# The last chunk's normalised x1 and combine products turned by TensorE in fp32 instead of by DMA, with a new order of the end

## The chip, the cores and the metric

One NeuronCore of a Trainium2 chip runs the whole kernel. The metric is the device time of one execution in microseconds. Each number below is from three runs of the kernel before, or from one profiled execution of it.

## The reference

The kernel computes a transformer block with adaptive normalisation on x of shape (2, 1024, 512). A modulation `mod = (silu(c) @ wmod)` gives shift, scale and gate for both halves. The first half is a layernorm, a convolution of three taps that yields q, k and v of 128 columns each, their projection to 16 heads of 64, causal softmax attention inside blocks of 128 rows, and two projections back to 512; the result is gated and added to x. This sum is called x1. The second half is

```
h     = layernorm(x1) * (1 + cb) + sb
base  = h @ base_w.T + base_b
res   = h @ A.T                       # 64 columns
probs = softmax(h @ router_w.T)       # 16 experts, the two best are kept and normalised
delta = einsum(combine, res, B)       # sum over experts and 64 columns
x     = x1 + gate * (base + 0.5 * delta)
```

For TensorE, `delta` is a product of the 1024 numbers combine[e] * res[r] of a row (the combine products, G in the kernel) with B laid out as 1024 x 512.

## The kernel before, in words

**Tiling.** The 2048 rows are cut into 8 chunks of 256 rows, a chunk into two blocks of 128. All products are made in fp16 with every operand split into a high half and a low half; one product is three passes (high-high, high-low, low-high) that accumulate in PSUM in fp32. The helper `passes` (lines 1028 to 1031) issues them, so most matmuls carry line 1030.

**The order of the work.** A long string `SCHEDULE` lists stages by hand as name:chunk:number. Each engine walks through the same list and issues its own part of every stage; an engine's queue is thus in the order of the list, and waits between engines are semaphores. A step placed early in the list can hold up later steps on its engine if its operands are late. `c:j:n` stands for n matmuls of the convolution, so that these can be laid in pieces between other stages.

**The stages of the second half**, in the order in which a chunk passes through them:
- `wo`, `pr`: the two projections of the attention; VectorE adds `pr` to x (line 941).
- `l2a`: VectorE's statistics (lines 949, 952), then GpSimd's inverse root in six small steps per call (lines 534 to 539). `l2b`: VectorE writes the normalised x1, `xn2` (line 963).
- `hs2`: ScalarE copies xn2 to fp16 (line 735), VectorE (in the last chunk, line 991) or GpSimd (line 585) makes the low half, and SP starts a DMA transpose of each block to `h2` (line 455).
- `lr`: logits and res on TensorE. `ro`, `rw`: the router on VectorE and ScalarE, ending in `cmb` (line 1004); in the last chunk it runs block by block.
- `G`: GpSimd multiplies cmb and res into 1024 columns of fp32 (line 614). `gh`: ScalarE and VectorE split G (lines 758 and 1013; for the very last block 754 and 1011), and SP starts a DMA transpose to `gT` (line 478).
- `fb`: 12 matmuls of h2 with the base weights. `fl`: 24 matmuls of gT with B into the same PSUM bank. VectorE then multiplies by the gate (line 1020), GpSimd adds to x1 (line 620; VectorE at line 1024 for the very last block), SP stores.
- `gbb`: GpSimd adds the gated bias to x1 (line 591).

Names of the form fl:6:0 below are stage, chunk and block. Chunks 0 to 6 share stages with later chunks' convolution and attention as filling; the end of chunk 7 has only the second halves of chunks 6 and 7 left. The tail of TensorE's list before is: fl:5:0, v:7:3, lr:6:0, pv:7:2, fl:5:1, pv:7:3, wo:7:0, pr:7:0, pr:7:1, fb:6:0, fb:6:1, fl:6:0, lr:7:0, lr:7:1, fb:7:0, fb:7:1, fl:6:1, fl:7:0, fl:7:1.

**Buffers.** W is one PSUM bank, so a `pv` or `wo` waits until VectorE has copied the one before it out (line 930). Three banks C turn round among `c`, `qk`, `v`, `ht`, `pr` and `lr`. The chunks' own x is turned by TensorE already: `ht` transposes it in fp32 against an identity (line 1058), and `hs` splits it from PSUM (ScalarE line 648, VectorE line 817).

Of the kernel before, what the change touches and what calls it, by code (L numbers as in the profile page):

```python
# [42 lines left out]
def bass_adaln_block(nc, x, cw_in, pw_in, wo_in, pj_in, bsw_in, btw_in, ar_in, small_in, pb_in, bb_in, wmod_in,  # L43
# [11 lines left out]
    STEPS = TAPS * DC * 3  # L55
    HALF = NC // 2
# [18 lines left out]
        e:1:3 xr:0:0 xr:1:0 l2a:0:0 pv:1:0 hs:4:0 hs:4:1 ht:4:0 m:2:0 ht:4:1 ph:1:2 s:2:0 nz:1:3 v:2:2 qk:2:7 v:2:3
        pv:1:1 e:2:0 l2b:0:0 qk:2:3 halo:4:0 qk:2:2 lb:0:1 s:2:1 hs2:0:0 v:2:0 ph:1:3 c:3:9 gbb:0:0 m:2:1 qk:2:6
        pv:1:2 sp:0:10 e:2:1 nz:2:0 na:5:0 c:3:54 pv:1:3 lr:0:0 ph:2:0 nb:5:0 c:3:9 ro:0:0 s:2:2 rw:0:0 wo:1:0 G:0:0
        m:2:2 qk:3:5 qk:3:0 fb:0:0 pr:1:0 pr:1:1 nz:2:1 nz:2:2 l2a:1:0 e:2:2 qk:3:4 m:2:3 ra:0:0 ph:2:1 qk:3:1
        gh:0:0 e:2:3 l2b:1:0 s:2:3 ra:0:1 nz:2:3 fb:0:1 v:2:1 c:3:27 pv:2:0 c:3:9 hs:5:0 m:3:0 sp:0:11 ht:5:0 ph:2:2
        s:3:0 qk:3:3 hs2:1:0 qk:3:2 fl:0:0 e:3:0 pv:2:1 ra:0:2 qk:3:6 G:0:1 qk:3:7 halo:5:0 m:3:1 sp:0:12 ht:5:1  # L80
        s:3:1 c:4:9 ph:2:3 hs:5:1 v:3:0 pv:2:2 gh:0:1 e:3:1 c:4:9 nz:3:0 c:4:18 fb:1:0 sp:0:13 ph:3:0 c:4:36 nz:3:1
        lr:1:0 s:3:2 ro:1:0 rw:1:0 m:3:2 gbb:1:0 pv:2:3 v:3:2 G:1:0 qk:4:0 v:3:3 fl:0:1 e:3:2 qk:4:1 qk:4:4 gh:1:0
        rb:0:0 G:1:1 na:6:0 nz:3:2 s:3:3 wo:2:0 v:3:1 ph:3:1 qk:4:5 c:4:9 xr:2:0 m:3:3 pv:3:0 nb:6:0 e:3:3 halo:6:0
        c:4:27 pr:2:0 fb:1:1 s:4:0 pr:2:1 nz:3:3 m:4:0 qk:4:7 ht:6:0 ph:3:2 gh:1:1 l2a:2:0 hs:6:0 e:4:0 v:4:0 fl:1:0
        qk:4:6 ph:3:3 s:4:1 l2b:2:0 m:4:1 pv:3:1 hs2:2:0 c:5:9 nz:4:0 c:5:27 qk:4:2 qk:4:3 na:7:0 fl:1:1 nz:4:1
        ra:0:3 e:4:1 qk:5:1 pv:3:2 lr:2:0 ph:4:0 rb:1:0 v:4:2 ro:2:0 m:4:2 rw:2:0 xr:3:0 v:4:1 e:4:2 nb:7:0 c:5:18
        s:4:2 G:2:0 c:5:45 v:4:3 ph:4:1 c:5:9 qk:5:4 nz:4:2 pv:3:3 s:4:3 v:5:2 ht:6:1 ht:7:0 halo:7:0 m:4:3 hs:6:1
        hs:7:0 wo:3:0 G:2:1 v:5:3 qk:5:7 qk:5:5 fb:2:1 gh:2:0 pr:3:0 pr:3:1 fb:2:0 e:4:3 l2a:3:0 v:5:1 qk:5:0 ph:4:2
        qk:5:3 pv:4:0 qk:5:2 gh:2:1 c:6:9 m:5:0 hs2:3:0 c:6:18 l2b:3:0 nz:4:3 s:5:0 e:5:0 ph:4:3 c:6:9 gbb:2:0
        gbb:3:0 c:6:36 pv:4:1 qk:5:6 m:5:1 fl:2:0 nz:5:0 s:5:1 nz:5:1 e:5:1 pv:4:2 fl:2:1 lr:3:0 s:5:2 ht:7:1 ph:5:0  # L90
        hs:7:1 ra:0:4 ro:3:0 m:5:2 e:5:2 rw:3:0 rb:2:0 qk:6:4 pv:4:3 sp:0:14 fb:3:1 fb:3:0 qk:6:0 G:3:0 qk:6:1
        ph:5:1 s:5:3 nz:5:2 xr:4:0 m:5:3 v:5:0 wo:4:0 gh:3:0 G:3:1 qk:6:5 e:5:3 c:6:36 pv:5:0 pr:4:0 pr:4:1 ph:5:2
        m:6:0 sp:0:15 gh:3:1 nz:5:3 qk:6:6 nz:6:0 ra:0:5 s:6:0 qk:6:2 e:6:0 pv:5:1 fl:3:0 ph:5:3 m:6:1 l2a:4:0
        gbb:4:0 s:6:1 c:7:9 qk:6:3 pv:5:2 c:7:18 l2b:4:0 e:6:1 c:7:9 qk:6:7 sp:0:16 ph:6:0 fl:3:1 pv:5:3 m:6:2 s:6:2
        hs2:4:0 qk:7:1 e:6:2 nz:6:1 v:6:2 v:6:0 wo:5:0 rb:3:0 c:7:9 ph:6:1 c:7:27 xr:5:0 lr:4:0 nz:6:2 xr:6:0 v:6:3
        ro:4:0 s:6:3 pr:5:0 pr:5:1 m:6:3 rw:4:0 qk:7:4 l2a:5:0 ph:6:2 G:4:0 qk:7:5 qk:7:2 fb:4:1 e:6:3 pv:6:0 qk:7:0
        fb:4:0 nz:6:3 G:4:1 v:6:1 qk:7:7 gh:4:0 m:7:0 pv:6:1 ph:6:3 l2b:5:0 nz:7:0 s:7:0 qk:7:6 e:7:0 hs2:5:0 qk:7:3
        m:7:1 c:7:36 pv:6:2 s:7:1 gh:4:1 ph:7:0 fl:4:0 e:7:1 pv:6:3 lr:5:0 nz:7:1 ro:5:0 rw:5:0 wo:6:0 s:7:2 m:7:2
        ph:7:1 G:5:0 pr:6:0 pr:6:1 e:7:2 nz:7:2 l2a:6:0 v:7:0 fl:4:1 s:7:3 gh:5:0 m:7:3 l2b:6:0 ph:7:2 e:7:3 G:5:1
        hs2:6:0 fb:5:1 fb:5:0 nz:7:3 v:7:2 pv:7:0 gh:5:1 gbb:5:0 v:7:1 pv:7:1 ph:7:3 fl:5:0 v:7:3 lr:6:0 xr:7:0  # L100
        ro:6:0 rw:6:0 G:6:0 pv:7:2 fl:5:1 G:6:1 pv:7:3 gh:6:0 gbb:6:0 wo:7:0 pr:7:0 pr:7:1 l2a:7:0 l2a:7:1 fb:6:0
        l2b:7:0 l2b:7:1 hs2:7:0 fb:6:1 hs2:7:1 gh:6:1 fl:6:0 lr:7:0 ro:7:0 lr:7:1 fb:7:0 fb:7:1 ro:7:1 rw:7:0 rw:7:1
        G:7:0 gbb:7:0 G:7:1 gh:7:0 gh:7:1 fl:6:1 fl:7:0 fl:7:1
# [939 lines left out]


# [280 lines left out]
```

## Time and profile before

| | us |
|---|---|
| median of 3 runs | 454.57 |
| lowest, highest run | 453.10, 457.18 |
| span of the profiled execution, first to last instruction | 452.4 |
| the profiled execution's own time | not listed; it lies above its span |
| TensorE matmuls busy | 430.0 (95%) |
| VectorE busy | 346.8 (77%) |
| ScalarE busy | 300.7 (66%) |
| GpSimd busy | 237.1 (52%) |

Times in the profile count from the first instruction. PE is TensorE's matmuls, PEld its weight loads, DVE VectorE, ACT ScalarE, POOL GpSimd, SP the queue that issues the DMAs. A matmul's shown duration includes the time in which its result drains while the next one already runs, so durations of neighbours overlap and the distance of starts is the price in the queue. A bracket at a row's end gives the idle time of the engine before it, and what ended that.

### The profile page before, as it was taken

The numbers are of one execution on the slowest core, as the hardware profiler recorded it, in microseconds if no ns is written. First come the engines' busy times: TensorE is split into PE (matmuls) and PEld (weight loads), VectorE is DVE, ScalarE is ACT, GpSimd is POOL, SyncE is SP. The second block draws the span as 40 slices with busy tenths as digits, with TensorE's granted clock in tenths as the row PEclk, the third lists the DMA queues.
The fourth block names the chain that finished last, engine by engine and source line by source line (L and its number), as shares of the span: only waits on it lengthen the run. The fifth ranks groups of instructions, "written<-read, shape, count | busy, mean of one in ns | idle before, by whom it ended". The sixth has DMA issues, their size and how long they took to land.

```text
span 452.4 us, 11387 instructions
## 1 busy us (share of the span) xinstructions
PE 430.0 (95%) x4284; PEld 285.9 (63%) x4284; DVE 346.8 (77%) x695; ACT 300.7 (66%) x976; POOL 237.1 (52%) x301
## 2 busy tenths in 40 slices
...
PEclk9899999999999999999999999999999999999999
...
GB/s 315 406 400 181 109 172 141 49 92 51 120 116 117 62 146 195 139 125 46 134 154 127 98 100 89 140 147 129 91 164 48 99 166 88 147 136 70 117 88 75
DMA packets 128006, 60.91 MB, mean 135 GB/s; under 512 B 117808, under 2 KB 118064, under 8 KB 127568
## 3 DMA queue, kind: packets, MB, share of 16 engines
...
q8 instruction: 34, 0.56, 0.5%
...
## 4 chain that ended last, share of the span: by engine, by line
PE 63%; DVE 13%; ACT 6%; DMA 5%; POOL 4%; SPq 4%; issue 3%; ACTq 0%; POOLq 0%; DVEq 0%
PE F L1030 16%; PE C L1160 15%; PE C L1030 11%; DMA gT<-g 4%; PE W L1030 4%; PE S L1206 3%; PE W L1223 3%; PE S L1030 2%; ACT prob L702 2%; SPq L472 2%; DVE nm L914 2%; SPq L455 2%; DVE p L920 2%; PE F L1074 2%; DVE qk L900 2%
## 5 line engine op out<-in xcount | busy, mean ns | idle before, releaser
L1160 PE MATMUL C<-hT,cw 128*128 128x256 f16 x864 | 101.9, 275 | 2.0 <-ACT cw L636 1.3
L576 POOL TENSOR_TENSOR prob<-prob,rinv 128x1024 f32<-128x1024 f32 x32 | 61.5, 1928 | 64.9 <-DVE rinv L925 52.2
L1160 PEld LDWEIGHTS C<-hT,cw 128*128 128x128 f16 x864 | 83.6, 99 | 16.8 <-issue 2.4
L702 ACT ACTIVATE prob<-S,nms 128x128 f32<-128x128 f32 x256 | 90.4, 378 | 1.2 <-DVE p L920 0.2
L1030 PE MATMUL F<-btw,gT 128*128 128x512 f16 x336 | 74.9, 379 | 0.3 <-DMA gT<-g 0.2
L675 ACT ACTIVATE qk<-C,bqk 128x256 f16<-128x256 f32 x128 | 52.7, 490 | 15.0 <-PE C L1030 13.9
L900 DVE SCALAR_TENSOR_TENSOR qk<-C,bqk,qk 128x256 f16<-128x256 f32 x128 | 54.2, 474 | 7.4 <-ACT qk L675 7.3
L1030 PEld LDWEIGHTS F<-btw,gT 128*128 128x128 f16 x336 | 32.4, 98 | 38.7 <-DMA gT<-g 1.0
L702 ACT ACTIVATION_READ_ACCUMULATOR prob<-S,nms 128x1 f32 x256 | 55.5, 217 | 0.0
L1030 PE MATMUL C<-cv,pw 128*128 128x256 f16 x384 | 49.5, 273 | 2.3 <-DVE v L908 1.3
L920 DVE SCALAR_TENSOR_TENSOR p<-prob,p 128x1024 f16<-128x1024 f32 x32 | 42.6, 1330 | 8.1 <-ACT p L711 7.7
L1030 PEld LDWEIGHTS C<-cv,pw 128*128 128x128 f16 x384 | 36.1, 98 | 13.4 <-issue 4.4
L914 DVE TENSOR_REDUCE nm<-S 128x4 f32<-128x512 f32 x64 | 40.9, 680 | 3.2 <-PE S L1206 3.2
L711 ACT ACTIVATE p<-prob 128x1024 f16<-128x1024 f32 x32 | 34.4, 1074 | 11.5 <-POOL prob L576 7.5
L1030 PE MATMUL F<-bsw,h 128*128 128x512 f16 x168 | 38.1, 379 | 0.0
L614 POOL TENSOR_TENSOR G<-cmb,lr 128x1024 f32<-128x1024 f32 x15 | 29.7, 1978 | 11.7 <-DVE g L1013 9.2
L1223 PE MATMUL W<-pt,v 128*64 128x128 f16 x768 | 27.5, 221 | 1.3 <-issue 0.7
L1223 PEld LDWEIGHTS W<-pt,v 128*64 128x64 f16 x768 | 22.4, 110 | 9.9 <-issue 7.7
L1030 PEld LDWEIGHTS F<-bsw,h 128*128 128x128 f16 x168 | 16.2, 98 | 18.4
L908 DVE TENSOR_TENSOR v<-C,v 128x512 f16<-128x512 f32 x32 | 21.7, 680 | 7.2 <-ACT v L686 7.1
L1206 PE MATMUL S<-qk 64*128 64x128 f16 x768 | 27.0, 217 | 0.0
L720 ACT ACTIVATE oT<-W 128x512 f16<-128x512 f32 x32 | 19.7, 616 | 10.0 <-PE W L1223 9.7
...
## 6 DMA issues: line engine op xcount, KB each, us to landing
...
```

The costliest lines, as they stand in the source:

```text
L576: nc.gpsimd.tensor_tensor(prob[:, i % 2], prob[:, i % 2], rinv[:, i % 2].unsqueeze(2).broadcast_to([P, 8, P]), ALU.mult).then_inc(p_normal, 1)
L614: nc.gpsimd.tensor_tensor(G_of(i), cmb[:, n].unsqueeze(2).broadcast_to([P, E, R]), lr[:, n, 0:R].unsqueeze(1).broadcast_to([P, E, R]), ALU ...
L675: nc.scalar.activation(qk16[:, HI, c], C[k][:, a * CH:(a + 1) * CH], ACT.Identity, bias=bqk[:, c:c + 1]).then_inc(c_hi, 1)
L702: ins = nc.scalar.activation(prob[:, i % 2, h], S[i % len(S)][h // 4][:, (h % 4) * P:(h % 4 + 1) * P], ACT.Exp, bias=nms[:, i % 2, h:h + 1 ...
L711: nc.scalar.activation(p16[:, HI], prob[:, i % 2], ACT.Copy, scale=P_SCALE).then_inc(p_hi, 1)
L900: ins = nc.vector.scalar_tensor_tensor(out=qk16[:, LO, c], in0=C[k][:, a * CH:(a + 1) * CH], scalar=bqk[:, c:c + 1], in1=qk16[:, HI, c], o ...
L914: ins = nc.vector.tensor_reduce(nm[:, i % 2, 4 * h:4 * h + 4], S[i % len(S)][h][:].rearrange("p (h k) -> p h k", h=4), AX.X, ALU.max, nega ...
L920: nc.vector.scalar_tensor_tensor(out=p16[:, LO], in0=prob[:, unit(j, n) % 2], scalar=P_SCALE, in1=p16[:, HI], op0=ALU.mult, op1=ALU.subtra ...
L1030: ins = nc.tensor.matmul(dst, stat(a), mov(b), start=first and i == 0, stop=last and i == 2)
L1160: ins = nc.tensor.matmul(bank_c[:, 0:CH], cw[:, i, a, c, tap, :], hT[:, j % 2, b, c, OWN - 1 + tap:OWN - 1 + tap + CH], start=step == 0, s ...
L1206: ins = nc.tensor.matmul(S[i % len(S)][h][:, q * P:(q + 1) * P], qk16[of_head, hi, c, b * P:(b + 1) * P], qk16[of_head, lo, NC + c, b * P: ...
L1223: ins = nc.tensor.matmul(w_bank(stage)[DH * h:DH * (h + 1), q * P:(q + 1) * P], v16[:, j % 2, hi, b, of_head], pt16[:, i % 2, lo, 4 * h + ...
```

## The change

Three things are changed; all work up to pv:7:2 keeps its order.

1. Chunk 7's xn2 is no longer split and turned by DMA. A new stage `th` has TensorE transpose the fp32 block (4 transposes of 128x128 into a C bank); `hs2` then copies the high half from PSUM on ScalarE and subtracts on VectorE, straight into the place that `lr` and `fb` read (a free part of hT).
2. Chunk 7's G is treated in the same way: stage `tg`, four of them, each 4 transposes of one half of a block's eight pieces; ScalarE and VectorE split it from PSUM into a free part of qk16. `gh:7:0` and `gh:7:1` go.
3. `fb` and `fl` on TensorE become numbered steps, `fa` (block 0) and `fz` (block 1), of which the list takes 12 or 24 at a time. The first 12 of a block are the old `fb`, the other 24 the old `fl`, which keeps its other engines' part under the name `fl`.

In TensorE's list the end is now: fl:5:0, v:7:3, lr:6:0, pv:7:2, half of fl:5:1, pv:7:3, the other half, wo:7:0, fb:6:0, pr:7:0, pr:7:1, fb:6:1, th:7:0, th:7:1, lr:7:0, half of fl:6:0, lr:7:1, the other half, fb:7:0, tg:7:0, tg:7:1, fb:7:1, half of fl:6:1, tg:7:2, tg:7:3, the other half, fl:7:0, fl:7:1. On VectorE fl:5:1 comes behind gh:6:0; gh:6:1 comes between l2a:7:1 and l2b:7:0; hs2:7:0 comes ahead of l2b:7:1; rw:7:0 comes behind lr:7:1. On GpSimd gbb:6:0 comes behind l2a:7:0 and l2a:7:1.

```
+        fz:5:12 pv:7:3 gh:6:0 fz:5:12 fl:5:1 wo:7:0 fa:6:12 G:6:1 pr:7:0 pr:7:1 l2a:7:0 l2a:7:1 gh:6:1 gbb:6:0 fz:6:12
+        l2b:7:0 th:7:0 hs2:7:0 l2b:7:1 th:7:1 hs2:7:1 lr:7:0 fa:6:12 ro:7:0 lr:7:1 rw:7:0 ro:7:1 G:7:0 rw:7:1 G:7:1
+        fa:6:12 fl:6:0 fa:7:12 tg:7:0 tg:7:1 fz:7:12 fz:6:12 tg:7:2 tg:7:3 gbb:7:0 fz:6:12 fl:6:1 fa:7:24 fl:7:0 fz:7:24
+        fl:7:1
...
+        h2_of = lambda j: h2[:] if j < NCH - 1 else hT[:, j % 2 - 1, :, :, OWN:OWN + CH]
+        gT_of = lambda j, b: (gT[:, b] if j < NCH - 1 else
+                              qk16[:, :, 4 * b:4 * b + 4, :].rearrange("p m a (h q) -> p m (a h) q", h=2))
...
# ScalarE
+                elif s == "hs2" and j == NCH - 1:
+                    k, idx = bank(C_USE["th", j, n])
+                    act.wait_ge(c_full[k], idx + 1)
+                    nc.scalar.activation(h2_of(j)[:, HI, :, n * P:(n + 1) * P], C[k][:].rearrange("p (c q) -> p c q", c=DC),
+                                         ACT.Copy).then_inc(h2_hi, 1)
...
# VectorE
+                    k, _ = bank(C_USE["th", j, n])
+                    part = h2_of(j)[:, :, :, n * P:(n + 1) * P]
+                    nc.vector.tensor_tensor(part[:, LO], C[k][:].rearrange("p (c q) -> p c q", c=DC), part[:, HI],
+                                            ALU.subtract).then_inc(c_done[k], 1)
...
# TensorE
+                elif s == "th":
+                    pe.wait_ge(xn2_ready, 2 * j + n + 1)
+                    k = c_bank(C_USE[stage])
+                    for c in range(DC):
+                        ins = nc.tensor.transpose(C[k][:, c * P:(c + 1) * P], xn2[:, n, c * P:(c + 1) * P], ident[:])
+                    ins.then_inc(c_full[k], 1)
+                elif s == "tg":
+                    i, first = 2 * j + n // 2, 4 * (n % 2)
+                    pe.wait_ge(g_ready, i + 1)
...
+                    if step in (3 * DC, 6 * DC) and j == NCH - 1:
+                        c_wait(C_USE["tg", j, 2 * i + step // (3 * DC) - 1])
```

## Rows read from the trace of the kernel before

**Rows 1.** The page, slices: granted TensorE clock, in tenths of full speed.

```profile
PEclk9899999999999999999999999999999999999999
```

**Rows 2.** Timeline of PE, the tail: start us, duration us, instruction, count, idle before.

```profile
400.17 5.35 PE L1030 MATMUL F<-btw,gT 128*128 128x512 f16 x24 [0.21 <-DMA gT<-g]
405.45 0.86 PE L1223 MATMUL W<-pt,v 128*64 128x128 f16 x24
407.73 2.79 PE L1030 MATMUL W<-oT,wow 128*128 128x256 f16 x24 [1.42 <-DVE oT L930]
411.62 1.47 PE L1030 MATMUL C<-pjw,att 128*128 128x512 f16 x6 [1.09 <-DVE att L935]
412.92 5.34 PE L1030 MATMUL F<-bsw,h 128*128 128x512 f16 x24
418.10 5.34 PE L1030 MATMUL F<-btw,gT 128*128 128x512 f16 x24
423.39 0.60 PE L1030 MATMUL C<-arw,h 128*128 128x80 f16 x12
424.81 0.60 PE L1030 MATMUL C<-arw,h 128*128 128x80 f16 x12 [0.81 <-DMA h<-h]
425.24 5.34 PE L1030 MATMUL S<-bsw,h 128*128 128x512 f16 x24
...
437.84 10.53 PE L1030 MATMUL S<-btw,gT 128*128 128x512 f16 x48 [2.07 <-DMA gT<-g]
```

**Rows 3.** Timeline, all engines, two stretches with fp32 transposes of earlier chunks.

```profile
246.43 1.04 PE L1058 MATMUL C<-ident,xa 128*128 128x128 f32 x8
...
247.30 2.78 PE L1030 MATMUL W<-oT,wow 128*128 128x256 f16 x24
...
286.98 0.66 PE L1058 MATMUL C<-ident,xa 128*128 128x128 f32 x4
...
288.31 0.69 DVE L817 TENSOR_TENSOR hT<-C,hT 128x512 f16<-128x512 f32 x1
```

**Rows 4.** Timeline of DVE, the tail.

```profile
402.92 0.67 DVE L930 SCALAR_TENSOR_TENSOR oT<-W,oT 128x512 f16<-128x512 f32 x1
...
416.82 0.55 DVE L963 TENSOR_SCALAR xn<-xa,mv,rs 128x512 f32<-128x512 f32 x1 [1.33 <-POOL rs L539]
418.92 0.55 DVE L963 TENSOR_SCALAR xn<-xa,mv,rs 128x512 f32<-128x512 f32 x1 [1.55 <-POOL rs L539]
```

**Rows 5.** Timeline of POOL, the tail.

```profile
414.80 0.24 POOL L534 TENSOR_SCALAR rs<-mv 128x1 f32<-128x1 f32 x1 [0.66 <-DVE mv L952]
...
415.77 0.19 POOL L536 TENSOR_TENSOR rs<-rs 128x1 f32<-128x1 f32 x1
...
427.77 1.90 POOL L614 TENSOR_TENSOR G<-cmb,lr 128x1024 f32<-128x1024 f32 x1 [2.25 <-DVE cmb L1004]
```

**Rows 6.** Timeline of POOL and of DVE, about the root of chunk 6.

```profile
382.62 1.22 POOL L536 TENSOR_TENSOR rs<-rs 128x2 f32<-128x2 f32 x1
...
382.57 1.22 DVE L1013 TENSOR_TENSOR g<-G,g 128x1024 f16<-128x1024 f32 x1
...
384.90 3.32 DVE L963 TENSOR_SCALAR xn<-xa,mv,rs 128x512 f32<-128x512 f32 x2
```

**Rows 7.** Windows (length, busy by engine, clock, DMA), and PE's timeline there.

```profile
14.50:18.00 3.50, 1.53 (x11) 0.73 (x10) 3.50 (x7) 3.10 (x6) 0.35 (x2) 0.94 1.00 406
18.00:21.40 3.40, 3.40 (x20) 1.92 (x22) 2.13 (x3) 3.16 (x6) 0.00 (x0) 0.56 1.03 398
...
434.00:438.00 4.00, 1.93 (x10) 0.70 (x8) 1.62 (x2) 1.06 (x1) 1.25 (x1) 1.00 0.69 131
...
14.43 0.60 PE L1058 MATMUL F<-ident,xa 128*128 128x128 f32 x4
16.36 0.38 PE L1160 MATMUL C<-hT,cw 128*128 128x256 f16 x2 [1.33 <-ACT cw L636]
17.38 3.49 PE L1160 MATMUL C<-hT,cw 128*128 128x256 f16 x16 [0.64 <-DVE cw L873]
```

More of the change, by code:

```diff
@@ L75, in bass_adaln_block @@
[L75 to L103, printed above, removed]
+        rp:0:0 ht:0:0 sil:0:0 na:0:0 na:1:0 halo:0:0 nb:0:0 nb:1:0 ht:0:1 row:0:0 cols:0:0 ht:1:0 ht:1:1 hs:0:0 hs:0:1
@@ new lines, in bass_adaln_block @@
+        hs:1:0 hs:1:1 sp:0:0 sp:0:3 c:0:18 vb:0:0 sp:0:1 sp:0:4 sp:0:2 vb:0:1 halo:1:0 na:2:0 c:0:36 halo:2:0 c:0:18
+        row:0:2 nb:2:0 qk:0:4 qk:0:5 cols:0:2 c:0:18 sp:0:6 sp:0:5 c:0:18 qk:0:1 qk:0:3 pick:0:1 v:0:1 qk:0:0 qk:0:6
+        pick:0:0 qk:0:7 v:0:3 qk:0:2 m:0:0 hs:2:0 hs:2:1 s:0:0 ht:2:0 ht:2:1 e:0:0 lt:0:0 pj:0:0 row:0:3 pk:0:0 nz:0:0
+        na:3:0 v:0:0 m:0:1 s:0:1 ph:0:0 c:1:27 v:0:2 nb:3:0 na:4:0 c:1:9 nz:0:1 c:1:9 e:0:1 c:1:27 bias:0:0 pj:0:1
+        cols:0:1 qk:1:1 m:0:2 ph:0:1 qk:1:4 pk:0:1 e:0:2 c:1:9 s:0:2 c:1:9 nb:4:0 c:1:18 qk:1:0 m:0:3 qk:1:6 pick:0:2
@@ new lines, in bass_adaln_block @@
+        s:0:3 qk:1:3 qk:1:2 pick:0:3 e:0:3 nz:0:2 ht:3:0 hs:3:0 v:1:2 halo:3:0 pv:0:0 lt:0:1 qk:1:5 v:1:0 ph:0:2 nz:0:3
+        qk:1:7 m:1:0 pv:0:1 v:1:3 s:1:0 sp:0:9 fbias:0:0 e:1:0 ph:0:3 nz:1:0 c:2:36 m:1:1 v:1:1 sp:0:8 c:2:9 s:1:1
+        pv:0:2 e:1:1 c:2:27 pick:0:4 hs:3:1 ht:3:1 ph:1:0 m:1:2 sp:0:7 qk:2:1 s:1:2 e:1:2 nz:1:1 nz:1:2 pv:0:3 pick:0:5
+        qk:2:5 c:2:36 s:1:3 m:1:3 ph:1:1 wo:0:0 qk:2:4 qk:2:0 lb:0:0 pr:0:0 pr:0:1 e:1:3 xr:0:0 xr:1:0 l2a:0:0 pv:1:0
+        hs:4:0 hs:4:1 ht:4:0 m:2:0 ht:4:1 ph:1:2 s:2:0 nz:1:3 v:2:2 qk:2:7 v:2:3 pv:1:1 e:2:0 l2b:0:0 qk:2:3 halo:4:0
@@ new lines, in bass_adaln_block @@
+        qk:2:2 lb:0:1 s:2:1 hs2:0:0 v:2:0 ph:1:3 c:3:9 gbb:0:0 m:2:1 qk:2:6 pv:1:2 sp:0:10 e:2:1 nz:2:0 na:5:0 c:3:54
+        pv:1:3 lr:0:0 ph:2:0 nb:5:0 c:3:9 ro:0:0 s:2:2 rw:0:0 wo:1:0 G:0:0 m:2:2 qk:3:5 qk:3:0 fa:0:12 pr:1:0 pr:1:1
+        nz:2:1 nz:2:2 l2a:1:0 e:2:2 qk:3:4 m:2:3 ra:0:0 ph:2:1 qk:3:1 gh:0:0 e:2:3 l2b:1:0 s:2:3 ra:0:1 nz:2:3 fz:0:12
+        v:2:1 c:3:27 pv:2:0 c:3:9 hs:5:0 m:3:0 sp:0:11 ht:5:0 ph:2:2 s:3:0 qk:3:3 hs2:1:0 qk:3:2 fa:0:24 fl:0:0 e:3:0
+        pv:2:1 ra:0:2 qk:3:6 G:0:1 qk:3:7 halo:5:0 m:3:1 sp:0:12 ht:5:1 s:3:1 c:4:9 ph:2:3 hs:5:1 v:3:0 pv:2:2 gh:0:1
@@ new lines, in bass_adaln_block @@
+        e:3:1 c:4:9 nz:3:0 c:4:18 fa:1:12 sp:0:13 ph:3:0 c:4:36 nz:3:1 lr:1:0 s:3:2 ro:1:0 rw:1:0 m:3:2 gbb:1:0 pv:2:3
+        v:3:2 G:1:0 qk:4:0 v:3:3 fz:0:24 fl:0:1 e:3:2 qk:4:1 qk:4:4 gh:1:0 rb:0:0 G:1:1 na:6:0 nz:3:2 s:3:3 wo:2:0 v:3:1
+        ph:3:1 qk:4:5 c:4:9 xr:2:0 m:3:3 pv:3:0 nb:6:0 e:3:3 halo:6:0 c:4:27 pr:2:0 fz:1:12 s:4:0 pr:2:1 nz:3:3 m:4:0
+        qk:4:7 ht:6:0 ph:3:2 gh:1:1 l2a:2:0 hs:6:0 e:4:0 v:4:0 fa:1:24 fl:1:0 qk:4:6 ph:3:3 s:4:1 l2b:2:0 m:4:1 pv:3:1
+        hs2:2:0 c:5:9 nz:4:0 c:5:27 qk:4:2 qk:4:3 na:7:0 fz:1:24 fl:1:1 nz:4:1 ra:0:3 e:4:1 qk:5:1 pv:3:2 lr:2:0 ph:4:0
@@ new lines, in bass_adaln_block @@
+        rb:1:0 v:4:2 ro:2:0 m:4:2 rw:2:0 xr:3:0 v:4:1 e:4:2 nb:7:0 c:5:18 s:4:2 G:2:0 c:5:45 v:4:3 ph:4:1 c:5:9 qk:5:4
+        nz:4:2 pv:3:3 s:4:3 v:5:2 ht:6:1 ht:7:0 halo:7:0 m:4:3 hs:6:1 hs:7:0 wo:3:0 G:2:1 v:5:3 qk:5:7 qk:5:5 fz:2:12
+        gh:2:0 pr:3:0 pr:3:1 fa:2:12 e:4:3 l2a:3:0 v:5:1 qk:5:0 ph:4:2 qk:5:3 pv:4:0 qk:5:2 gh:2:1 c:6:9 m:5:0 hs2:3:0
+        c:6:18 l2b:3:0 nz:4:3 s:5:0 e:5:0 ph:4:3 c:6:9 gbb:2:0 gbb:3:0 c:6:36 pv:4:1 qk:5:6 m:5:1 fa:2:24 fl:2:0 nz:5:0
+        s:5:1 nz:5:1 e:5:1 pv:4:2 fz:2:24 fl:2:1 lr:3:0 s:5:2 ht:7:1 ph:5:0 hs:7:1 ra:0:4 ro:3:0 m:5:2 e:5:2 rw:3:0
@@ new lines, in bass_adaln_block @@
+        rb:2:0 qk:6:4 pv:4:3 sp:0:14 fz:3:12 fa:3:12 qk:6:0 G:3:0 qk:6:1 ph:5:1 s:5:3 nz:5:2 xr:4:0 m:5:3 v:5:0 wo:4:0
+        gh:3:0 G:3:1 qk:6:5 e:5:3 c:6:36 pv:5:0 pr:4:0 pr:4:1 ph:5:2 m:6:0 sp:0:15 gh:3:1 nz:5:3 qk:6:6 nz:6:0 ra:0:5
+        s:6:0 qk:6:2 e:6:0 pv:5:1 fa:3:24 fl:3:0 ph:5:3 m:6:1 l2a:4:0 gbb:4:0 s:6:1 c:7:9 qk:6:3 pv:5:2 c:7:18 l2b:4:0
+        e:6:1 c:7:9 qk:6:7 sp:0:16 ph:6:0 fz:3:24 fl:3:1 pv:5:3 m:6:2 s:6:2 hs2:4:0 qk:7:1 e:6:2 nz:6:1 v:6:2 v:6:0
+        wo:5:0 rb:3:0 c:7:9 ph:6:1 c:7:27 xr:5:0 lr:4:0 nz:6:2 xr:6:0 v:6:3 ro:4:0 s:6:3 pr:5:0 pr:5:1 m:6:3 rw:4:0
@@ new lines, in bass_adaln_block @@
+        qk:7:4 l2a:5:0 ph:6:2 G:4:0 qk:7:5 qk:7:2 fz:4:12 e:6:3 pv:6:0 qk:7:0 fa:4:12 nz:6:3 G:4:1 v:6:1 qk:7:7 gh:4:0
+        m:7:0 pv:6:1 ph:6:3 l2b:5:0 nz:7:0 s:7:0 qk:7:6 e:7:0 hs2:5:0 qk:7:3 m:7:1 c:7:36 pv:6:2 s:7:1 gh:4:1 ph:7:0
+        fa:4:24 fl:4:0 e:7:1 pv:6:3 lr:5:0 nz:7:1 ro:5:0 rw:5:0 wo:6:0 s:7:2 m:7:2 ph:7:1 G:5:0 pr:6:0 pr:6:1 e:7:2
+        nz:7:2 l2a:6:0 v:7:0 fz:4:24 fl:4:1 s:7:3 gh:5:0 m:7:3 l2b:6:0 ph:7:2 e:7:3 G:5:1 hs2:6:0 fz:5:12 fa:5:12 nz:7:3
+        v:7:2 pv:7:0 gh:5:1 v:7:1 gbb:5:0 pv:7:1 ph:7:3 fa:5:24 fl:5:0 v:7:3 lr:6:0 xr:7:0 ro:6:0 rw:6:0 G:6:0 pv:7:2
@@ L111, in bass_adaln_block @@
             begun[j] += n
+        elif name in ("fa", "fz"):
+            ORDER += [("f", j, (FZ.index(name), k)) for k in range(ffn_begun[name, j], ffn_begun[name, j] + n)]
+            ffn_begun[name, j] += n
         else:
@@ L447, in _ @@
                     sp.dma_start(xb[:, j % 2], xin[j + 2]).then_inc(ld_xb[j % 2], 16)
-                elif s == "hs2":
+                elif s == "hs2" and j < NCH - 1:
                     if j > 0:
@@ L1042, in c_wait, with h2_wait @@
                 pe.wait_ge(c_done[k], idx + 1)
+            def h2_wait(j, blocks):
+                for b in blocks:
+                    if j == NCH - 1:
+                        c_wait(C_USE["th", j, b])
+                    else:
+                        pe.wait_ge(h2_moved[b], 16 * (j + 1))
             pe.wait_ge(pool_chain, N_IDENT)
```

92 lines of the change are left out of this document (47 added, 45 removed).

## Prediction, made before the changed kernel ran

> **What bounds the kernel now.** I read the page's slices first, then the chain of waits, then TensorE's timeline. Outside its first slices the kernel is one stream of matmuls at full clock [rows 1], and the chain that ends last runs through TensorE in the tail. So the end is a sum: TensorE's work in the tail plus its holes. The trace of before is the same instruction stream as the changed one up to pv:7:2; the first difference is inside fl:5:1, which starts at 400.17 us [rows 2]. From there on I count queue time: 24 matmuls of 512 columns take 412.92 to 418.10 = 5.18 us (0.216 each; the 5.34 shown ends 0.17 later, when the last has drained). Work of before: fl:5:1 5.18, pv:7:3 0.8, wo:7:0 2.6 (2.79 less the drain), pr 6 x 0.216 = 1.3, fb:6 5.18, fl:6:0 5.18, two lr of 0.43 (424.81 to 425.24), fb:7 5.18, fl:6:1 5.18, fl:7 10.36, in all 41.8. The last two products start at 437.84 and have left the queue at 448.2. So 48.0 us passed and **6.2 us were holes**: 1.5 before wo, 1.3 before pr, 1.0 before lr:7:1, 2.2 before fl:7:0 (waiting for the DMA transpose of g), the rest small [rows 2]. After 448.2 come the drain, two VectorE steps, the store: unchanged.
>
> **What is added on TensorE.** 8 transposes of xn2 and 16 of G. Eight fp32 transposes take the queue from 246.43 to 247.30 = 0.87, so 0.109 each [rows 3]; 24 cost **2.6 us**, all on the critical engine. If each of the six groups of four also paid its full 0.66 [rows 3] it would be 4.0; if VectorE were waited for anyway, 0. I take 2.6, since four of the groups stand between dense matmuls as in the row. The Trainium skill ("TensorE: Matmul & The Clock Gate", Part 4: PE-mode transpose) gives about 275 ns for one such transpose inside a kernel; as a serial price that would be, as an estimate from that page, 6.6 us for 24 and the sum 4 us more. The row has that same duration for one and shows them overlapping, so the row's spacing is used.
>
> **What is removed or refilled.** Four DMA transposes of chunk 7, their SP issues, and the hole of 2.2 and of 1.0 behind them go. By halves:
> - pv:7:3 now stands at the middle of fl:5:1, at 402.76. It needs pv:7:2's copy, which VectorE ends at 402.92 + 0.67 = 403.59 [rows 4], because the router step of chunk 6 is ahead of it there. New hole 0.88; bounds 0 to 0.9. The second half runs to 407.0.
> - wo:7:0 is ready 2.28 after pv:7:3 started (405.45 to 407.73), at 405.9, so it starts at 407.0: its hole is gone. Then fb:6:0 (2.59) to 412.2. pr was ready 3.89 after wo's start (407.73 to 411.62); on VectorE the copy of fl:5:1 (0.69, as a copy of that size in [rows 3]) now stands behind gh:6:0 and ahead of att: 411.6 at the latest. pr starts at 412.2, **0.6 later than before**, with no hole. fb:6:1 ends at 416.1 (before: 418.1).
> - On SP the store of fl:5:1 moves behind gh:6:0's transpose; on GpSimd fl:5:1's add stands ahead of G:6:1, and gbb:6:0 moves behind both roots; fl:6:0's add and copy move behind the router. Nobody on the path waits for these, save as below.
>
> **Where the new holes open.** th:7:0 stands directly behind fb:6:1 and waits for xn2. Before, xn2 of block 0 was begun 416.82 - 411.62 = 5.2 after pr started and was ready at 417.37, with fb:6:0, fb:6:1 and fl:6:0 as its cover. Now only 2.59 of work lies between pr and th:7:0. Shifted by 0.6, xn2 would be ready at 418.0. But gh:6:1 (1.22 on VectorE) now stands between l2a:7:1 and l2b:7:0, beside the six small GpSimd steps of the root (414.80 to 416.82 before [rows 5]). That pair stands in the trace: under gh's VectorE step from 382.57 the root's third step took 1.22 [rows 6] instead of 0.19 [rows 5]. Shifted, the root is at its third step at 416.4 (415.77 before) and gh, on a VectorE that was free from 416.82 - 1.33 = 415.5 before [rows 4], holds it from 416.1 to 417.35: +0.8 (bounds 0 and 1.0). So xn2 comes at 418.85 and TensorE stands still from 416.1: **2.7 us**.
> - th:7:1 waits for block 1's xn2. On VectorE that now stands behind the low half of block 0: transposes to the end of the low half took 286.98 to 289.0 = 2.0 [rows 3], so it is free at 420.9; and there gbb:6:0, which starts when the roots end at 420.3, is on GpSimd. Beside GpSimd's work xn2 took 1.66 each (3.32 for two) instead of 0.55 [rows 4, 6]: bounds 421.45 and 422.55. I take 421.85, below the middle, since gbb's first add will be half done by then. th:7:0 has left at 419.27: **hole 2.6 us**.
> - Then lr:7:0, fl:6:0 (its gT was moved at the latest by 418.10), lr:7:1, fb:7, tg, fl:6:1, fl:7 have no hole. lr:7:1 stands behind half of fl:6:0, and on VectorE rw:7:0 behind lr:7:1: that delays G:7:0. Before, it was done 429.67 - 423.39 = 6.3 after lr:7:0 started [rows 2, 5]; now 6.3 plus 1.2 from 422.3, so 429.8. tg:7:0 is reached at 422.3 + 0.9 + 5.18 + 2.59 = 431: 1.2 us of cover. If it were gone the excess would be paid one to one. The turned halves of G:7:0 (2.0 by the same rows) are needed only after fb:7:1 and fl:6:1, G:7:1's after fl:7:0.
>
> **Sum at full clock.** Work 41.8 + 2.6 = 44.4; holes 0.9 + 2.7 + 2.6 = 6.2; end 400.17 + 50.6 = 450.8 against 448.2: **+2.6 us**. The holes only change place, and the transposes come on top.
>
> **The clock.** From 416.1 to 421.9 TensorE then does four transposes and otherwise nothing. In the trace the granted clock fell once from 2.4 to 1.2 GHz (1.00 to 0.50): after fp32 transposes up to 15.0, a wait of 1.33, two matmuls, and a wait of 0.64 [rows 7]. A mean of 0.94 over 3.5 us and 0.56 over the next 3.4 make 0.42 + 2.99 = 3.4 us at 0.50, and in it 16 matmuls of 256 columns took 3.49 (0.22 each; the 24 of wo take 2.6 at full clock, 0.11). With TensorE kept busy that is a loss of **1.7 us**. One hole of 2.2 did not lower it: 1.00 from 434 to 438 [rows 7]. The new stretch is longer and emptier than the one that fell, so I take 1.7; bounds 0 and 3.4 (low twice). The same section of the Trainium skill says that transposes do not count as work that brings the full clock; by that the two holes would be one. The fall after the transposes in this trace agrees and does not prove it.
>
> Forecast: 2.6 + 1.7 = +4.3 on a span of 452.35: 456.7. What lies around the span isn't shown for the profiled execution: 0.75 if it was the fastest run (453.10), 2.2 if the median (454.57). That gives 457.4 to 458.9. The two slower runs may hold a clock fall of their own, so I stay near the lower: **457.5 us**, 0.65% over the median.
>
> **Rivals.**
> - Holes as said, clock stays full: +2.6, 455.7. For: the hole of 2.2 that cost nothing. Against: two holes with only transposes between.
> - Holes longer or clock low twice (xn2 behind both adds, G:7:0 late): +6 to +8, 458.5 to 460.5. For: xn2 of 1.66 beside GpSimd's adds [rows 6], and gbb:6:0 now lies there whole.
> - Faster: th's waits do not open. Place: th:7:0 and th:7:1; price: without these 5.3 us the end comes at 445.5, 2.7 earlier, 450.4 to 451.9. It decides at 2.7: if the two together stay below that, the kernel is not slower. For it: old holes of 5.0 are really refilled. Against: the 5.2 us from pr to xn2 and the 2.1 from one xn2 to the next (416.82, 418.92) [rows 4] have no cover but 2.59.
>
> **Chances.** Forecast 0.5, full clock 0.2, longer 0.15, faster 0.15. About 1% (4.5 us) is what a measurement of this kernel tells from no change. The forecast's own spread (bounds of root and xn2, -1.2 to +0.9, and the clock) lies mostly inside 1%, a third outside; the longer case mostly outside: slower 0.32. The faster case reaches 2.7 and passes 1% only with luck in the runs: 0.06. Same 0.62. Range: from 453.5 (part of the faster case, little or no clock loss) to 461.0 (clock low twice).
>
> **What would show it.** After: th:7:0 idle about 2.7 for xn2 and th:7:1 about 2.6; the root's third step at 1.2 under gh:6:1; no hole before wo, pr and fl:7:0; four transposes in about 0.43; granted clock below 1 somewhere from 418 to 428. Wrong if pr starts before 412, if xn2 comes before 417.5, if tg waits for G, or if the clock stays at 1.00.

## The result, and the profile after

| | before | after |
|---|---|---|
| median | 454.50 us | 458.13 us |
| lowest, highest | 453.10, 457.18 | 457.06, 459.85 |
| span of the profiled execution | 452.4 | 458.1 |
| that execution's mean granted clock | 0.995 | 0.989 |

The ratio of after to before is 1.0071, with a 95% interval of 1.0046 to 1.0096: the changed kernel is slower by 0.7%. The interval excludes 1, yet the difference lies inside the 1% that I had called no change; the median is 0.6 us above the forecast of 457.5. The profiled execution of after took 459.85, the longest of its six runs and 1.75 more than its span. Between time and span lie 1.75 to 1.94 us in every run whose span is listed. So the profiled execution of before took about 454.2, and not the 453.10 that the forecast leaned to.

First TensorE's timeline of the changed kernel, from fl:5:1 on, to be held against [rows 2] (start us, duration us, instruction, count, idle before it and its cause):

```profile
400.69 2.76 PE L1315 MATMUL F<-btw,gT 128*128 128x512 f16 x12
404.03 0.86 PE L1251 MATMUL W<-pt,v 128*64 128x128 f16 x24 [0.57 <-DVE oT L945]
404.82 2.76 PE L1315 MATMUL F<-btw,gT 128*128 128x512 f16 x12
407.42 2.78 PE L1051 MATMUL W<-oT,wow 128*128 128x256 f16 x24
410.04 2.75 PE L1311 MATMUL F<-bsw,h 128*128 128x512 f16 x12
412.63 1.46 PE L1051 MATMUL C<-pjw,att 128*128 128x512 f16 x6
413.93 2.75 PE L1311 MATMUL F<-bsw,h 128*128 128x512 f16 x12
419.12 0.66 PE L1271 MATMUL C<-ident,xn 128*128 128x128 f32 x4 [2.44 <-DVE xn L978]
422.13 1.11 PE L1271 MATMUL C<-ident,xn 128*128 128x128 f32 x4 [2.35 <-DVE xn L978]
423.04 1.01 PE L1051 MATMUL C<-arw,hT 128*128 128x80 f16 x12
423.84 4.74 PE L1315 MATMUL F<-btw,gT 128*128 128x512 f16 x12
428.42 0.59 PE L1051 MATMUL C<-arw,hT 128*128 128x80 f16 x12
...
434.02 1.04 PE L1278 MATMUL C<-ident,G 128*128 128x128 f32 x8
434.90 2.75 PE L1311 MATMUL S<-bsw,hT 128*128 128x512 f16 x12
...
443.54 10.52 PE L1315 MATMUL S<-btw,qk 128*128 128x512 f16 x48
```

Read it by the distances of the starts. The holes before wo, pr and fl:7:0 are gone. In their place stand two waits for xn2 (L978 in the new numbering): fb:6:1 has left the queue at 413.93 + 2.59 = 416.52 and th:7:0 starts at 419.12, 2.60 later; th:7:0 has left at 419.55 and th:7:1 starts at 422.13, 2.58 later. Behind them comes the second thing to see: the first half of fl:6:0 lasts 4.74, where the same 12 matmuls take 2.76 above. The windows say why (length, busy time and count of PE, PEld, DVE, ACT and POOL, granted clock, DMA share, GB/s):

```profile
416.00:419.00 3.00, 0.68 (x4) 0.10 (x1) 2.05 (x4) 0.00 (x0) 2.42 (x8) 1.00 0.05 9
419.00:422.00 3.00, 0.66 (x4) 0.42 (x4) 1.62 (x3) 0.60 (x1) 2.67 (x7) 0.84 0.86 165
422.00:424.00 2.00, 1.87 (x17) 1.80 (x18) 0.16 (x2) 0.60 (x1) 1.20 (x1) 0.50 0.00 0
424.00:428.00 4.00, 4.00 (x12) 1.37 (x10) 1.17 (x5) 0.88 (x5) 0.00 (x0) 0.52 0.00 0
428.00:429.00 1.00, 1.00 (x16) 0.71 (x15) 0.00 (x0) 0.00 (x0) 0.00 (x0) 1.00 0.06 16
```

TensorE is busy 1.34 us of the six from 416 to 422; then its clock stands at 1.2 GHz (0.50) until shortly before 428, well after it is busy again.

The start of fl:5:1 varies from one execution to the next, with the same kernel too (400.17 before, 399.64 and 399.19 in two more executions of it below). So I compare tails: from the start of fl:5:1 until the last matmul has left the queue (start of the last 48 plus 10.36). It was 48.0 before. Here it is 453.9 - 400.69 = 53.2.

### The profile page after: what moved, and what is told of

Read it like the earlier page. It is cut to its first block, busy times and chain, and to the rows that moved or that the text cites. A ratio compares the mean times of both kernels' runs of the same rounds, so it can differ in the third digit from the quotient of the medians.

```text
span 458.1 us, 11433 instructions
## 1 busy us (share of the span) xinstructions
PE 434.2 (95%) x4308; PEld 288.6 (63%) x4308; DVE 344.7 (75%) x697; ACT 299.6 (65%) x978; POOL 237.0 (52%) x301
## 4 chain that ended last, share of the span: by engine, by line
PE 65%; DVE 12%; ACT 6%; DMA 5%; POOL 5%; issue 3%; SPq 3%; ACTq 0%; DVEq 0%
PE C L1188 15%; PE F L1315 12%; PE C L1051 11%; PE F L1311 6%; PE W L1051 3%; PE S L1234 3%; PE W L1251 3%; ACT prob L712 2%; PE S L1315 2%; DVE nm L929 2%; DVE p L935 2%; DMA gT<-g 2%; SPq L483 2%; PE F L1102 2%; DVE qk L915 2%
## 5 line engine op out<-in xcount | busy, mean ns | idle before, releaser
L1315 PE MATMUL F<-btw,gT 128*128 128x512 f16 x336 | 77.3, 386 | 0.4 <-DMA gT<-g 0.3
L945 DVE SCALAR_TENSOR_TENSOR oT<-W,oT 128x512 f16<-128x512 f32 x32 | 21.8, 681 | 6.5 <-ACT oT L730 6.4
```

What stands on the lines that cost most here:

```text
L1315: ins = nc.tensor.matmul(f_bank(use)[:], gT_of(j, i)[:, a, c, :], btw[:, b, c, :], start=False, stop=step == STEPS_F - 1)
```

## The experiments

My theory had three terms: 24 transposes at 0.109 us each, two waits for xn2 that take the place of the old holes, and the clock that falls behind them. The rivals were: the router's chain to G:7:0 sets the end (1), the transposes alone are the loss (2), the clock is a bystander (3), the waits are set by the chain from pr alone (4).

**The waits filled.** The first run leaves every instruction in and moves TensorE's pieces only:

```
-l2a:7:0 l2a:7:1 gh:6:1 gbb:6:0 fz:6:12 l2b:7:0 th:7:0 hs2:7:0 l2b:7:1 th:7:1 hs2:7:1 lr:7:0 fa:6:12 ro:7:0 lr:7:1
-rw:7:0 ro:7:1 G:7:0 rw:7:1 G:7:1 fa:6:12 fl:6:0 fa:7:12 tg:7:0 tg:7:1 fz:7:12 fz:6:12 tg:7:2 tg:7:3 gbb:7:0 fz:6:12
+l2a:7:0 l2a:7:1 gh:6:1 gbb:6:0 fz:6:12 fa:6:12 l2b:7:0 th:7:0 hs2:7:0 l2b:7:1 fa:6:12 th:7:1 hs2:7:1 lr:7:0 fa:7:12
+ro:7:0 lr:7:1 rw:7:0 ro:7:1 G:7:0 rw:7:1 G:7:1 fl:6:0 fz:7:12 fz:6:12 tg:7:0 tg:7:1 fz:6:12 tg:7:2 tg:7:3 gbb:7:0
```

> TensorE's list alone is reordered: half of fl:6:0 stands ahead of th:7:0 and half ahead of th:7:1, fb:7:0 behind lr:7:0, and tg:7:0 behind fb:7:1 and half of fl:6:1. Theory (the two waits for xn2, 2.6 us each in the profile of the changed kernel, and the clock fall that follows them, 1.7 to 2.9 us, are the loss; the transposes cost 2.6 us more): each of the two waits falls to under 0.5 us, the clock stays at 1.00 from 418 to 430, and the time falls by 6 to 8 us against the changed kernel, to 450.5 to 452.5. Rival 1 (the router's chain through VectorE and GpSimd to G:7:0 sets the end): TensorE's holes only move to tg:7:0, and the time stays within 1.5 us of 458.1. Rival 2 (the transposes themselves are the loss, by more than 0.109 us each): the time falls by less than 3 us.

Measured: 451.27, ratio to before 0.9928 (0.9902 to 0.9953), 6.9 below the changed kernel. TensorE's timeline:

```profile
414.92 2.75 PE L1315 MATMUL F<-btw,gT 128*128 128x512 f16 x12
417.53 0.66 PE L1271 MATMUL C<-ident,xn 128*128 128x128 f32 x4
418.02 2.75 PE L1315 MATMUL F<-btw,gT 128*128 128x512 f16 x12
420.61 0.60 PE L1271 MATMUL C<-ident,xn 128*128 128x128 f32 x4
421.05 0.59 PE L1051 MATMUL C<-arw,hT 128*128 128x80 f16 x12
...
434.02 10.52 PE L1315 MATMUL S<-btw,qk 128*128 128x512 f16 x48
```

Each th starts as the half of fl:6:0 ahead of it leaves the queue, the clock stays at 1.00 in all windows from 416 to 438, and the tail is 45.4 (398.95 to 444.38). Rivals 1 and 2 fall: the router's chain has room, and 24 transposes do not stop this kernel from beating the one before.

**The clock alone.** Two runs leave the waits as they are and occupy TensorE in them:

```
 elif s == "th":
+    for c in range(11):
+        nc.tensor.matmul(W[0][:], bsw[:, HI, c % DC, 0:P], bsw[:, HI, c % DC, :], start=True, stop=True)
```

> 11 fp16 matmuls of 128x512, whose result nobody reads, stand ahead of each of th:7:0 and th:7:1, to keep TensorE busy for 2.4 us of each wait of 2.6 us. Nothing waits less. Theory (the clock falls because TensorE stands still there, and that costs 1.7 to 2.9 us): the granted clock stays at 1.00 from 418 to 430, th starts where it did, and the time falls by 1.5 to 2.9 us, to 455.2 to 456.6. Rival 3 (the clock fall is a bystander, or falls whatever the engine does): the time stays within 0.5 us of 458.1 or rises by the matmuls that don't fit.

```
 elif s == "th":
+    for c in range(22):
+        nc.tensor.transpose(W[0][:, 0:P], gbB[:, 0, c % DC * P:(c % DC + 1) * P], ident[:])
```

> As the run with 11 matmuls ahead of each th, but with 22 fp32 transposes of 128x128 (0.109 us each, 2.4 us in all) in their place. If transposes count for the clock as matmuls do: clock at 1.00, time as in the run with matmuls, 455.2 to 456.6. If they do not count, as the section on transposes in the Trainium skill's page on TensorE says: the clock falls at about 421 as in the changed kernel, and the time stays at 457.5 to 459.

Measured: 455.73 with matmuls (1.0024, 1.0007 to 1.0041) and 456.23 with transposes (1.0039, 1.0022 to 1.0056), against 458.13. TensorE's timeline with matmuls:

```profile
415.60 2.54 PE L1269 MATMUL W<-bsw 128*128 128x512 f16 x11
418.20 0.66 PE L1273 MATMUL C<-ident,xn 128*128 128x128 f32 x4
418.70 2.54 PE L1269 MATMUL W<-bsw 128*128 128x512 f16 x11
421.21 0.66 PE L1273 MATMUL C<-ident,xn 128*128 128x128 f32 x4
421.71 0.59 PE L1051 MATMUL C<-arw,hT 128*128 128x80 f16 x12
422.14 2.76 PE L1317 MATMUL F<-btw,gT 128*128 128x512 f16 x12
424.73 0.59 PE L1051 MATMUL C<-arw,hT 128*128 128x80 f16 x12
```

th:7:0 starts 2.60 behind the end of fb:6:1, as in the changed kernel: nothing waited less. From th:7:1 to lr:7:1 it is 424.73 - 421.21 = 3.52, in the changed kernel 428.42 - 422.13 = 6.29. That is the clock's price in the changed kernel's profiled execution, **2.8 us**, and rival 3 falls. The windows of the run with transposes (columns as above):

```profile
416.00:419.00 3.00, 2.96 (x26) 2.63 (x24) 1.84 (x3) 0.00 (x0) 2.50 (x7) 1.00 0.15 30
419.00:422.00 3.00, 3.00 (x27) 2.80 (x27) 1.64 (x2) 0.60 (x1) 2.67 (x7) 1.00 0.76 144
422.00:425.00 3.00, 3.00 (x27) 1.81 (x27) 1.26 (x5) 1.30 (x6) 0.93 (x1) 1.00 0.02 5
```

From 416.2 to 422.3 TensorE issued nothing but fp32 transposes (22, 4, 22 and 4), and the clock stayed at 1.00, so the time that was expected if transposes do not count is not what was measured. The tails of the two runs, 50.5 and 50.2, are what the sum at full clock gave for the change: 50.6.

**The transposes' price.**

```
-for c in range(4):
+for c in [0, 1, 2, 3] * 2:
     ins = nc.tensor.transpose(C[k][:, c * P:(c + 1) * P], G_flat(i)...
```

> Each of the 16 transposes of G is issued twice into the same place, nothing else changes. Theory (0.109 us of the queue each, all on the path): +1.7 us against the changed kernel, 459.9. Rival 2 (a group of transposes pays its latency, 0.27 each): +4.4 us, 462.5. Rival 1 (TensorE's queue isn't the end): within 0.5 us of 458.1.

Measured: 459.84, ratio 1.012 (1.009 to 1.015), 1.7 above the changed kernel. The timeline of TensorE shows the price itself (the last two lines), and above it th:7:1 and lr:7:1:

```profile
421.00 1.11 PE L1271 MATMUL C<-ident,xn 128*128 128x128 f32 x4 [2.07 <-DVE xn L978]
...
426.46 0.59 PE L1051 MATMUL C<-arw,hT 128*128 128x80 f16 x12
...
432.07 1.91 PE L1278 MATMUL C<-ident,G 128*128 128x128 f32 x16
433.81 2.75 PE L1311 MATMUL S<-bsw,hT 128*128 128x512 f16 x12
```

16 transposes take 1.74 = 0.109 each; in the changed kernel 8 take 434.90 - 434.02 = 0.88. So rival 2 falls, and with the median rival 1.

The tail of this execution, 54.0, is only 0.8 longer than that of the changed kernel's, because the clock cost less: from th:7:1 to lr:7:1 it is 5.46, and less the 3.52 from above that is 1.9 instead of 2.8. The clock was at 0.50 for 6.8 us in both, but here it fell at 418.2 (a granted clock of 0.61 from 418 to 419), just before TensorE stood still, so some 2.4 us of the low stretch passed in the wait, against 1.1 in the changed kernel.

**What makes xn2 late.**

```
-l2a:7:1 gh:6:1 gbb:6:0 fz:6:12 ... lr:7:0 fa:6:12 ro:7:0 lr:7:1 ... rw:7:1 G:7:1 fa:6:12
+l2a:7:1 fz:6:12 ... lr:7:0 fa:6:12 ro:7:0 gh:6:1 lr:7:1 ... rw:7:1 G:7:1 gbb:6:0 fa:6:12
```

> In the changed kernel only gh:6:1 moves behind ro:7:0 and gbb:6:0 behind G:7:1, so that neither lies beside the root or xn2. Theory (gh:6:1 holds the root's third step and gbb:6:0 holds xn2 of block 1): the third step takes 0.19 instead of 0.89 us, xn2 of block 1 0.55 instead of 1.02; the wait of th:7:0 falls from 2.6 to 1.9, that of th:7:1 from 2.6 to 2.1; time -1.2 us at equal clock (457), and the clock still falls. Rival 4 (the two waits are set by the chain from pr alone): no change of either wait, 458.1.

Measured: 456.49, ratio 1.0044 (1.0029 to 1.0059), 1.6 below the changed kernel. First the timeline of all engines in the changed kernel:

```profile
416.41 1.19 DVE L1034 TENSOR_TENSOR g<-G,g 128x1024 f16<-128x1024 f32 x1
416.77 0.89 POOL L546 TENSOR_TENSOR rs<-rs 128x1 f32<-128x1 f32 x1
...
420.53 2.67 POOL L601 TENSOR_TENSOR xa<-xa,gbBB 128x512 f32<-128x512 f32 x2
421.05 1.02 DVE L978 TENSOR_SCALAR xn<-xa,mv,rs 128x512 f32<-128x512 f32 x1
```

Then the same view of this run:

```profile
415.01 0.20 POOL L546 TENSOR_TENSOR rs<-rs 128x1 f32<-128x1 f32 x1
...
416.07 0.55 DVE L978 TENSOR_SCALAR xn<-xa,mv,rs 128x512 f32<-128x512 f32 x1 [1.34 <-POOL rs L549]
...
416.67 0.66 PE L1271 MATMUL C<-ident,xn 128*128 128x128 f32 x4 [1.76 <-DVE xn L978]
...
418.60 0.54 DVE L978 TENSOR_SCALAR xn<-xa,mv,rs 128x512 f32<-128x512 f32 x1
...
419.20 0.82 PE L1271 MATMUL C<-ident,xn 128*128 128x128 f32 x4 [1.87 <-DVE xn L978]
```

The root's third step (L546) falls from 0.89 to 0.20 and block 1's xn2 from 1.02 to 0.54, as expected. By the queue the waits are 1.93 and 2.10 instead of 2.60 and 2.58: 1.2 us less, so rival 4 falls. The clock still fell in the profiled execution (0.59 from 419 to 422), for 3.4 us; from th:7:1 to lr:7:1 it is 424.37 - 419.20 = 5.17, so it cost 1.65. What is left of both waits is the chain from pr to xn2 itself, which the run with the waits filled covers with work.

**Turning by TensorE with the old order ahead of it.**

```
-fz:5:12 pv:7:3 gh:6:0 fz:5:12 fl:5:1 wo:7:0 fa:6:12 G:6:1 pr:7:0 pr:7:1 l2a:7:0 l2a:7:1 gh:6:1 gbb:6:0 fz:6:12 ...
+fz:5:24 fl:5:1 G:6:1 pv:7:3 gh:6:0 gbb:6:0 wo:7:0 pr:7:0 pr:7:1 l2a:7:0 l2a:7:1 fa:6:12 l2b:7:0 l2b:7:1 fz:6:12
+gh:6:1 fa:6:24 fl:6:0 th:7:0 hs2:7:0 th:7:1 hs2:7:1 lr:7:0 ro:7:0 lr:7:1 rw:7:0 ro:7:1 G:7:0 rw:7:1 G:7:1
+fa:7:12 fz:7:12 fz:6:12 tg:7:0 tg:7:1 fz:6:12 tg:7:2 tg:7:3 gbb:7:0 fl:6:1 ...
```

> The changed kernel's transposes on TensorE, but the order of before in front of them: fl:5:1 whole ahead of pv:7:3, pr straight behind wo, fb:6:0, fb:6:1 and fl:6:0 ahead of th:7:0. Theory (the loss lies in the order, not in turning by TensorE): the holes of 1.5 and 1.3 us before wo and pr come back, the waits for xn2 are gone, lr:7:0 waits about 1.2 us for its split operand, the clock stays at 1.00: end of TensorE 400.17 + 44.4 + 4.0 = 448.6 against 448.2 before, so 454.5 to 455.5, 2.5 to 3.5 us below the changed kernel. Rival 2 (the transposes are the loss): it stays at 457.5 to 459.

Measured: 454.0, ratio 0.9982 (0.9967 to 0.9998), half a microsecond below what was expected. TensorE's timeline:

```profile
407.97 2.79 PE L1051 MATMUL W<-oT,wow 128*128 128x256 f16 x24 [1.42 <-DVE oT L945]
411.85 1.47 PE L1051 MATMUL C<-pjw,att 128*128 128x512 f16 x6 [1.08 <-DVE att L950]
...
425.53 1.20 PE L1051 MATMUL C<-arw,hT 128*128 128x80 f16 x24 [0.98 <-DVE hT L1008]
```

The holes before wo and pr are back, th does not wait, lr waits 1.1 by the queue. Rival 2 falls. The tail is 48.6 against 48.0 before: the transposes cost about what the removed DMA waits gave. Why the median is still lower than before's, the next runs make likely.

**The kernel before, three times more.** Each is the kernel before, unchanged.

> The kernel before, unchanged, one more profiled execution: most of its timed runs have a mean granted clock of 0.990 to 0.992, the profiled one had 0.995. If the clock falls in its tail too, at the 2.2 us hole before fl:7:0, this shows in 0.50 for about 3.4 us somewhere after 436 and a span of 453 to 454 instead of 452.4. If the clock stays at 1.00 in the tail, the low mean comes from the start of the kernel.

> As the run before it: a further execution of the kernel before, for the place of the second clock fall. Clock of 0.991 or 0.992: 0.50 either after 436 (tail) or for 6.8 instead of 3.4 us near 18 (start).

> As the two runs before it: a third further execution of the kernel before. Clock of 0.991 or 0.992: 0.50 either after 436 (tail) or for 6.8 instead of 3.4 us near 18 (start).

Measured: 455.33, 454.00 and 453.18, with mean clocks of 0.992, 0.992 and 0.995. TensorE's timeline of the first of them:

```profile
429.94 5.34 PE L1030 MATMUL F<-btw,gT 128*128 128x512 f16 x24
437.34 12.22 PE L1030 MATMUL S<-btw,gT 128*128 128x512 f16 x48 [2.06 <-DMA gT<-g]
```

and its windows about the hole before fl:7:0:

```profile
436.00:440.00 4.00, 2.66 (x8) 1.05 (x9) 1.72 (x2) 0.00 (x0) 1.26 (x1) 0.73 0.67 126
440.00:444.00 4.00, 4.00 (x17) 1.65 (x16) 0.00 (x0) 0.00 (x0) 0.00 (x0) 0.84 0.40 108
```

The 48 last matmuls take 12.22 instead of the 10.53 of [rows 2]: the clock falls behind the hole of 2.2 us here, for 1.7 us of price. The second execution shows the same (12.22; its span is only 452.2, as its fl:5:1 starts at 398.31); the third, at 0.995, doesn't (10.53). Of 44 further timed runs of the kernel before, taken beside the experiments, 31 have a mean clock of 0.987 to 0.993 and a median of 455.19, and 13 have 0.994 or more and a median of 453.58: 1.6 us apart.

In those runs the place of the low clock was not seen; that it is the hole before fl:7:0 is shown for two executions. It can lie elsewhere. The run with the old order has no such hole; its profiled execution has a mean of 0.992 all the same, with 1.00 in the tail, and its slices show the clock low for longer at the start (6 in the second slice, where [rows 1] has 8):

```profile
PEclk9699999999999999999999999999999999999999
```

Still, of the five kernels of this document whose profile has 1.00 in the whole tail, only 7 of 48 runs have a mean below 0.994, against 31 of 44 here. That most of the 31 fell at the hole before fl:7:0 is therefore likely, not shown.

**A last hole.** On top of the filled kernel, `pv:7:2` moves ahead of `ro:6:0`:

```
-lr:6:0 xr:7:0 ro:6:0 rw:6:0 G:6:0 pv:7:2
+lr:6:0 xr:7:0 pv:7:2 ro:6:0 rw:6:0 G:6:0
```

> The kernel in which fl:6:0 fills the waits for xn2 (451.27), with pv:7:2 moved ahead of ro:6:0, so that its copies on ScalarE and VectorE no longer stand behind chunk 6's router. Theory (the hole of 0.7 us before pv:7:3 is the router's step on VectorE): the hole falls to 0.1 to 0.4 (then pv:7:3 waits for the DMA transpose of p), time -0.3 to -0.6 against that kernel, 450.7 to 451.0; nothing waits for the later router of chunk 6. Rival 1 (the router's chain sets the end): slower than 451.3 by up to 0.7 us.

Measured: 450.32, ratio 0.9903 (0.9885 to 0.9922), 4.4 us below the kernel before and the best of all. It is 0.95 below the filled kernel, more than the 0.3 to 0.6 expected. pv:7:3 starts 2.70 after fl:5:1 (399.49 to 402.19), where in the filled kernel it was 3.48 and the half product ahead of it takes 2.59: the hole falls from 0.9 to 0.1. th:7:0 now waits 0.3, so the tail is 44.9 instead of 45.4. The other half of the 0.95 is not explained; the intervals of the two runs overlap.

The tails side by side, in us:

| kernel | tail | median |
|---|---|---|
| before (clock full in the tail) | 48.0 | 454.50 |
| before (first further execution, clock low in the tail: the last 48 leave after 12.05) | 49.7 | |
| after | 53.2 | 458.13 |
| after, gh:6:1 and gbb:6:0 moved | 51.1 | 456.49 |
| after, waits occupied by matmuls, by transposes | 50.5, 50.2 | 455.73, 456.23 |
| after, tg twice | 54.0 | 459.84 |
| transposes with the old order | 48.6 | 454.00 |
| after, waits filled by fl:6:0 | 45.4 | 451.27 |
| the same, pv:7:2 first | 44.9 | 450.32 |

## Why the prediction came out, step by step

- **Transposes, 24 x 0.109 = 2.6.** Right: 0.109 in the changed kernel and with twice as many. One fp32 transpose lasts 0.27 us, but the next starts 0.109 behind it, so the serial price of 6.6 us is not paid here. The figure that this price was worked out from stands in the Trainium skill ("TensorE: Matmul & The Clock Gate", Part 4: PE-mode transpose) for a bf16 tile.
- **Hole before pv:7:3, 0.88.** Measured 0.75 (404.03 less 403.28); its cause, the router's step on VectorE, is shown by moving it. pr starting 0.6 later than before: measured from fl:5:1's start 11.94 against 11.45, so 0.5.
- **Waits of 2.7 and 2.6 for xn2.** Measured 2.60 and 2.58. The root's third step took 0.89: 0.7 more than its 0.19, where the working had 0.8 more and the list of signs a step of 1.2. Moving gh:6:1 and gbb:6:0 gave back the 0.7 and 0.5. The Trainium skill ("SBUF — State Buffer", Who interferes with whom) says that of a VectorE and a GpSimd instruction that share their port pair the second blocks until the first is done; the rows 0.89 against 0.20 and 1.02 against 0.54 agree: the root's step ended 0.06 us behind gh:6:1 (417.66 and 417.60).
- **Sum at full clock, 50.6.** Measured 50.5 and 50.2, where the clock was kept up.
- **The clock's price, 1.7.** The mechanism was right, the size of this term was not: in the profiled execution the clock stayed low for 6.8 us instead of 3.4 and cost 2.8. The price depends on how much of the low stretch falls on work: the three executions of the new order that show one paid 2.8, 1.9 (tg twice) and 1.65 (gh:6:1 and gbb:6:0 moved). Three of the six runs after have a mean clock of 0.989 like the profiled one, three 0.992; runs of the second kind weren't seen in a profile of this kernel.
- **"One hole of 2.2 did not lower it."** This step failed. It was read from one execution of the kernel before and left that kernel without a clock term; two of three more show the clock falling behind just that hole, at a price of 1.7. By the timed runs this is likely the more common case. If all 31 of the 44 runs paid 1.7, it would be 1.2 on the average; less the share of low means in the kernels with a full clock in the tail (7 of 48), 0.9. Both are estimates.
- **From span to time.** I put 0.75 to 2.2 around the span and leaned to the low end; it is 1.75 to 1.94. The forecast was 4.3 on a base of 453.2; measured are 3.6 on 454.50. The change was put 0.7 too high and the base 1.3 too low, and the two misses cancel in part: that only 0.6 lies between 457.5 and 458.13 is partly luck. By the measured terms the change is 2.4 (tail at full clock, 50.4 against 48.0) + 2.1 (the mean of the three prices) - 0.9 to 1.2 = 3.3 to 3.6. This is an estimate, as its two clock terms rest on a few profiles.

The rival of a full clock falls: none of the six runs after has a mean of 0.994 or more, and 11 of 12 have it where matmuls occupy the waits. The longer rival has its clock low twice as long in the profiled execution, and that execution's 459.85 lies in its range; the median doesn't. The faster rival named the right place: with the two waits closed the kernel is faster. It needed an order that the change doesn't have.
